# Turning the attention output in pieces between the stages of the routing, and scaling its first half inside the recurrence

## The chip, the cores and the metric

One core of one Trainium2 chip. The time is device microseconds of one launch. The kernel is written engine by engine: TensorE (PE: matmuls and transposes), VectorE (DVE), ScalarE (ACT), GpSimd (POOL) and SyncE (SP, which issues most transfers) each run a program of their own, in order, and meet by semaphores that are counted up by `then_inc` and waited for by `wait_ge`.

## The reference, cut to what matters

A block on 8 images of 256 tokens plus a class token (T = 257), 256 channels: a token mixer, then a gated delta-rule attention with 16 heads of 16, then a mixture of 8 experts, two for each token. All is float32.

```python
o, S = _delta_rule(q, k, v, beta)
o = o * jax.lax.rsqrt(jnp.mean(o * o, axis=-1, keepdims=True) + EPS) * o_norm_w
out = o.transpose(0, 2, 1, 3).reshape(b, l, HIDDEN) @ Wo.T
...
h = h + attention(_layernorm(h))
h = h + _L0_ffn_ref(_layernorm(h), Wg, W1, W2, W3)      # routing: scores, top 2 of 8, softmax
```

The change lies between `_delta_rule` and the routing: the norm of each head's output, its transposition, the product with `Wo`, the second layer norm, the scores and the top 2.

## The kernel before, in words

**The recurrence.** The 257 positions are 17 chunks of 16 (NC = 17, CH = 16), in two parts (`HALVES`): chunks 0 to 7 (NA = 8) and 8 to 16 (NB = 9). The 16 groups of half an image (G) lie as four sets of four (NS = 4). For each chunk c PE does `values(c)` (L1787 in the second part: 8 matmuls with the identity), `from_state(c)` (L1817: 64 matmuls with the state `SBD`), ACT copies the result from PSUM to `UO` in two halves (`updates_out`, L939, each counts `u_ready`), PE does `to_state(c)` (L1831: 64 matmuls, the first half after the first copy, the second after the second, then counts `b_done`), and in the second part DVE masks the new state out of PSUM in four instructions (`state_out`, L1353, each counts `s_ready`). These go round once for each chunk.

**The output norm.** Beside that, ACT squares a chunk's outputs (`squared`, L966) into one of two buffers `sqo` and DVE sums each head's squares (`squares_summed`, L1360) into `osum`. `squared(c, m)` waits until the sum number m - 2 is done, for its buffer. Step 8 has one square, each of the steps 9 to 16 two, its own and that of a chunk of the first part, so the 17 are done with step 16. In ACT's program the squares of step c stand between `updates_out(c)` and `updates_out(c + 1)`; in DVE's the sums of step c stand behind `state_out(c)`. Then, over all 544 values of a partition at once: DVE mean plus eps (L1371), ACT logarithm and exponential (L988, L990), three DVE steps that refine the root (L1374 to L1376), and eight multiplications of `UO` by it, two for each set s, after each pair of which `on_ready` counts (L1380). DVE then scales `Wo` by the norm's weights (L1384, `wo_ready`).

**The turning.** PE turns `UO` in 20 pieces, k = 0 to 19, five for each set: four transposes each, the fifth one (L1863), into the banks 2 and 3 of PSUM by turns, and ACT copies each piece to `oT` (L995, `ot_taken`). Only when all 20 are turned does PE go on. SP starts the loads of the expert weights W1 and W2 when the recurrence is done (L605), those of W3 when piece 14 is turned (L608).

**The stages.** Nine tiles b (two times 128 rows; the last has the 8 class tokens). PE's loop: `attn_out(b + 1)` (L1875, 8 matmuls into bank b % 2, counts `p_ready`), `score(b - 1)` (four transposes L1886, ACT's copy L1018, 8 matmuls L1894), `ranks(b - 2)` (small matmuls L1906 to L1909, banks 6 and 7 by turns). DVE's `stage(b)`: it waits for `p_ready`, adds the product to h (L1397), forms tile b's mean and variance (L1410, L1417, counts `var_ready`), normalizes tile b - 1 (L1085, counts `x2_ready`), takes the top two of tile b - 2 (to L1476, counts `hot_ready`) and the slots of tile b - 3 (to L1470, counts `slot_ready`). ACT makes the first estimate of each root between (`near_rsqrt`, L1004 and L1007). POOL sends each tile's rows to their experts' regions in four indirect transfers for each full tile, 34 in all (L745). SP fills the regions' ends with zeros once the counts are known (L614), waits for all transfers, and loads the first expert tile.

**The experts.** 40 tiles of 128 rows: PE L1933 and L1948, the same rhythm to the end; then the results are gathered, weighted and stored.

What gates a product with `Wo` today:

```python
def attn_out(b):
    pe.wait_ge(ot_taken, 5 * (b // 2 + 1) if b < B else 20)
    ge(pe, x2_ready, b - 1)
```

Of the kernel before, what the change touches and what calls it, by code (L numbers as in the profile page):

```python
# [10 lines left out]
ALU = mybir.AluOpType  # L11
# [4 lines left out]
P = 128  # L16
# [3 lines left out]
NH, HD = 16, C // 16  # L20
# [25 lines left out]
EPS = 1e-6  # L46

# [47 lines left out]
def vit_block(nc, x_ch, x_tok, cls_tok, tWq, tWk, tWv, tbq, tbk, tbv, w_bias, mask, out_w, out_b, ln_g, ln_b,  # L95
              aWq, aWk, aWv, aWb, aWo, conv_q, conv_k, conv_v, o_norm, Wg, W1, W2, W3, out):
    with ExitStack() as ctx:
# [674 lines left out]
        def _(act):  # L772
# [195 lines left out]

            weights_of(0, range(4))
# [17 lines left out]
            act.wait_ge(ov_ready, 1)  # L987
            nc.scalar.activation(oy, osum, ACT.Ln).then_inc(act_step, 1)  # L988
            act.wait_ge(act_step, 5)
            nc.scalar.activation(oy, oy, ACT.Exp, scale=-0.5).then_inc(ov_near, 1)  # L990
            for s in range(NS):
                for k in range(5 * s, 5 * s + 5):
                    c, n = 4 * (k % 5), min(4, NC - 4 * (k % 5))
                    act.wait_ge(ot_done, k + 1)
                    nc.scalar.copy(oT[:, 4 * s:4 * s + 4, c * CH:(c + n) * CH].rearrange("p j (c t) -> p c j t", t=CH),  # L995
                                   ps[:, 2 + k % 2, 0:n * P].rearrange("p (c j r) -> p c j r", c=n, j=4)[:, :, :, CH:]
                                   ).then_inc(ot_taken, 1)
# [13 lines left out]
            for n in range(B + 1):  # L1011
                if n < B:
# [7 lines left out]
                               ).then_inc(x2T_ready, 1)  # L1020
            act.wait_ge(gd_ready, 1)
# [45 lines left out]
        def _(dve):  # L1067
# [293 lines left out]

            for c in range(NA, NC):
# [6 lines left out]
            flat = [a.rearrange("p s c h -> p (s c h)") for a in (osum, oy, ot)]  # L1369
            dve.wait_ge(osum_ready, NC)  # L1370
            V.scalar_tensor_tensor(out=flat[0], in0=flat[0], scalar=1.0 / HD, in1=epsq[:, :], op0=ALU.mult, op1=ALU.add  # L1371
                                   ).then_inc(ov_ready, 1)
            dve.wait_ge(ov_near, 1)
            st.link(V.tensor_tensor(flat[2], flat[1], flat[1], ALU.mult))  # L1374
            st.link(V.scalar_tensor_tensor(out=flat[2], in0=flat[2], scalar=-0.5, in1=flat[0], op0=ALU.mult, op1=ALU.mult))
            st.link(V.scalar_tensor_tensor(out=flat[1], in0=flat[2], scalar=1.5, in1=flat[1], op0=ALU.add, op1=ALU.mult))  # L1376
            for s in range(NS):
                for p, (c, n) in enumerate(HALVES):
                    rows = UO[p][:, s].rearrange("p c (h d) -> p (c h) d", h=HG)
                    last = V.tensor_tensor(rows, rows, oy[:, s, c:c + n].rearrange("p c h -> p (c h)").unsqueeze(2)  # L1380
                                           .to_broadcast([P, n * HG, HD]), ALU.mult)
                last.then_inc(on_ready, 1)

            V.tensor_scalar(wo[:, :, :], wo[:, :, :], onw[:, 0:1], None, ALU.mult).then_inc(wo_ready, 1)  # L1384

            def stage(b):
# [47 lines left out]
                if w3:  # L1434
                    bank = ps[:, 6 + (b - 3) % 2, 0:(TT + 1) * E].rearrange("p (t e) -> p t e", e=E)
# [141 lines left out]
        def _(pe):  # L1577
# [278 lines left out]
            for k in range(20):  # L1856
                s = k // 5
                if k % 5 == 0:
                    pe.wait_ge(on_ready, s + 1)
# [164 lines left out]
```

## Time and profile before

| | |
|---|---|
| median of 3 runs | 784.83 us (780.66 to 786.85) |
| the profiled execution | 782.96 us |
| its span in the trace | 781.2 us |
| mean granted TensorE clock of the span | 0.831 |
| busy in the span | PE 572.8 us, DVE 444.5, ACT 305.2, POOL 148.6 |
| the second part's recurrence | 396 to 432 us of the span |
| norm, scaling and turning | 432 to 454 us |
| the stages with the routing, and the scatter | 454 to 524 us |
| the experts | 524 to 750 us |

Times in the views are microseconds from the start of the span; the profiled execution lies 1.8 us above its span, outside of it. A granted clock of 1.00 is 2.4 GHz, 0.50 is 1.2 GHz; a mean between them is a mixture of the two.

### The profile page before, as it was taken

Reading aid. Unit: us, or ns where it says so; the run is one execution under the profiler, and the core shown is the slowest. Engines: PE = TensorE matmul, PEld = TensorE weight load, DVE = VectorE, ACT = ScalarE, POOL = GpSimd, SP = SyncE. Lnnn points to the kernel's source line nnn. Section 1 sums busy time; section 2 is a strip of 40 time slices with the busy share of each in tenths; the row PEclk is TensorE's granted clock in tenths of the full one; section 3 lists DMA queues with packets and bytes.
Section 4 is the critical chain, followed back from the end, with each engine's and each line's share of the span. In section 5 each row is a group of like instructions: output and inputs, shape, how many; then the busy total and the mean of one; then the engine's idle time right before and its main releaser. Section 6 shows DMA issues by size and latency. Waiting matters only on the chain.

```text
span 781.2 us, 17132 instructions
## 1 busy us (share of the span) xinstructions
PE 572.8 (73%) x6204; PEld 408.8 (52%) x6205; DVE 444.5 (57%) x1099; ACT 305.2 (39%) x669; POOL 148.6 (19%) x181
## 2 busy tenths in 40 slices
PE   2787788876895401676888478619999999999940
PEld 1665566654775301464667466505565666666620
DVE  2488899986937999951855846732222222222216
ACT  1134688876651403753834321102222222222213
POOL 3222212211030000000800005741111111111112
PEclk9798999988885755855797687659999999999985
DMA  4201102211159873024030892231212121222227
GB/s 133 66 28 42 37 21 69 73 42 44 43 139 244 222 170 107 4 48 82 4 111 5 303 343 69 100 118 34 51 44 47 47 47 47 46 49 47 48 88 256
DMA packets 79871, 68.76 MB, mean 88 GB/s; under 512 B 36112, under 2 KB 69944, under 8 KB 79424
## 3 DMA queue, kind: packets, MB, share of 16 engines
q1 hardware_dynamic: 75200, 57.33, 27.1%
q0 software_dynamic: 3520, 9.49, 3.4%
q10 hardware_dynamic: 1088, 1.05, 0.5%
q8 instruction: 45, 0.74, 0.4%
q14 instruction: 18, 0.15, 0.1%
HBM read 39.60 MB, written 23.66 MB: 81 GB/s over the span
## 4 chain that ended last, share of the span: by engine, by line
PE 53%; DVE 25%; ACT 7%; issue 6%; DMA 4%; SPq 2%; POOL 2%; DVEq 0%; POOLq 0%; ACTq 0%
PE ps L1933 18%; PE ps L1948 9%; DVE arena L1241 5%; PE ps L1630 4%; DVE arena L1159 4%; PE ps L1875 3%; PE ps L1831 3%; ACT arena L463 2%; PE ps L1941 2%; DVE arena L1307 2%; PE ps L1599 2%; DVE arena L1111 2%; PE ps L1817 2%; PE ps L1608 2%; PE ps L1768 2%
## 5 line engine op out<-in xcount | busy, mean ns | idle before, releaser
L1933 PE MATMUL ps<-arena 128*128 x320 | 152.1, 599 | 17.9 <-DVE arena L1540 17.9
L1540 DVE STREAM_TRANSPOSE arena<-arena 128x256 f32<-128x256 f32 x40 | 17.8, 445 | 141.4 <-DMA arena<-expert_in 141.4
L1933 PEld LDWEIGHTS ps<-arena 128*128 128x128 f32 x320 | 58.4, 193 | 60.2 <-issue 58.3
L1948 PE MATMUL ps<-arena 128*128 x320 | 75.7, 379 | 0.8 <-ACT arena L1033 0.8
L753 POOL DMA_INDIRECT pair_out<-arena,pair_id x40 | 38.4, 960 | 197.5 <-ACT arena L1038 194.5
L1948 PEld LDWEIGHTS ps<-arena 128*128 128x128 f32 x320 | 60.7, 190 | 25.9 <-issue 19.6
L1159 DVE SCALAR_TENSOR_TENSOR arena<-arena,taps 128x257 f32<-128x257 f32 x144 | 64.0, 513 | 8.2 <-ACT arena L800 8.2
L1630 PE MATMUL ps<-arena 128*128 128x257 f32 x192 | 55.4, 435 | 11.7 <-ACT arena L789 5.5
L1038 ACT COPY arena<-ps 128x256 f32<-128x256 f32 x40 | 14.9, 372 | 112.9 <-PE ps L1948 112.9
L1768 PE MATMUL ps<-arena 64*32 64x128 f32 (+1 forms) x1088 | 20.8, 285 | 49.4 <-DMA arena<-arena 43.7
L1630 PEld LDWEIGHTS ps<-arena 128*128 128x128 f32 x192 | 39.1, 213 | 25.1 <-ACT arena L800 9.9
L1028 ACT ACTIVATE arena<-ps 128x512 f32<-128x512 f32 x40 | 23.9, 597 | 64.4 <-PE ps L1933 64.4
L1768 PEld LDWEIGHTS ps<-arena 64*32 64x32 f32 x1088 | 16.6, 120 | 53.1 <-DMA arena<-arena 43.9
L1241 DVE TENSOR_TENSOR arena<-arena 128x480 f32<-128x480 f32 (+28 forms) x62 | 43.2, 739 | 0.3
L1599 PE MATMUL ps<-arena 128*128 128x256 f32 x128 | 32.9, 415 | 10.3 <-POOL arena L707 10.3
L745 POOL DMA_INDIRECT expert_in<-arena,slot x34 | 33.2, 975 | 35.7 <-DVE slot L1470 27.2
L927 ACT ACTIVATE arena<-arena,minus 128x256 f32<-128x256 f32 x50 | 21.7, 511 | 39.5 <-issue 38.7
L732 POOL TENSOR_SCALAR arena<-arena,minus 128x256 f32<-128x256 f32 x9 | 8.9, 985 | 140.5 <-PE ps L1797 137.8
L1599 PEld LDWEIGHTS ps<-arena 128*128 128x128 f32 x128 | 26.1, 209 | 16.6 <-POOL arena L707 9.2
L463 ACT ACTIVATE arena<-arena,mask 128x512 f32<-128x512 f32 (+1 forms) x49 | 31.8, 736 | 0.0
L798 ACT COPY arena<-ps 128x257 f32<-128x257 f32 x48 | 17.8, 370 | 35.9 <-PE ps L1630 34.8
L1550 DVE TENSOR_TENSOR arena<-arena,ps 128x512 f32<-128x512 f32 x40 | 27.5, 688 | 7.2 <-PE ps L1933 6.3
(217 smaller groups left out, 1096.6 us busy)
## 6 DMA issues: line engine op xcount, KB each, us to landing
arena<-in_W SPq DMA_DIRECT2D x24, 512.0 KB, 9.1
arena<-expert_in SPq DMA_DIRECT2D x160, 32.0 KB, 1.7
arena<-pair_out SPq DMA_DIRECT2D x8, 512.0 KB, 6.8
gram<-arena SPq DMA_DIRECT2D x16, 144.0 KB, 3.8
arena<-gram SPq DMA_DIRECT2D x4, 576.0 KB, 10.3
arena<-arena SPq DMA_DIRECT2D x16, 144.0 KB
v_rows<-h SPq DMA_DIRECT2D x16, 136.0 KB, 10.1
h<-v_rows SPq DMA_DIRECT2D x4, 544.0 KB, 5.7
```

What stands on the lines that cost most here:

```text
L463: last = masked(out, k, mask8[:, r, 0:1], None, *how) if how else masked(out, k, mask8[:, r, 0:1])
L745: nc.gpsimd.indirect_dma_start(out=expert_in, out_offset=bass.IndirectOffsetOnAxis(ap=slot[0:rows, k, n:n + 1], axis=0), in_=x2[0:rows, n, ...
L753: nc.gpsimd.indirect_dma_start(out=pair_out, out_offset=bass.IndirectOffsetOnAxis(ap=pair_id[:, j.slot:j.slot + 1], axis=0), in_=ys[:, j.s ...
L1028: nc.scalar.activation(sil, ps[:, j.slot, :], ACT.Silu).then_inc(sil_ready, 1)
L1159: last = V.scalar_tensor_tensor(out=c, in0=pre[:, n, k:T + k], scalar=taps[:, n // 2, n % 2, k:k + 1], in1=c, op0=ALU.mult, op1=ALU.add)
L1241: return tmp, V.tensor_tensor(tmp, row.unsqueeze(1).to_broadcast([P, w, m, n]), YT[p][:, 0:w, :, col].unsqueeze(3).to_broadcast([P, w, m, ...
L1550: V.tensor_tensor(hid[:, j.slot, :], sil, ps[:, 2 + j.slot, :], ALU.mult).then_inc(hid_ready, 1)
L1599: last = mm(ndp[j][:, w, :], ekv[:, b.slot, s, w, j * P:(j + 1) * P], ew[:, s, :], start=(s == 0), stop=(s == 1))
L1630: last = mm(ps[0:rows, 6 + (b.slot + n) % 2, 0:T], lhsT, rhs[j], start=(j == 0), stop=(j == CJ - 1))
L1768: last = mm(ps[32 * j:32 * j + 32, 2 * (c % 2) + q, s * w:(s + 1) * w], Yc[p][half, s, j, c - c0, :], rows[half, 4 * s + j].rearrange("p r ...
L1933: last = mm(ps[:, bank + j.slot, :], xsT[:, j.slot, c * P:(c + 1) * P], w[:, ds(e, 1), c, :].rearrange("p o f -> p (o f)"), start=(c == 0) ...
L1948: last = mm(ps[:, 6, 0:C], hidT[:, j.slot, f * P:(f + 1) * P], w3[:, ds(e, 1), f, :].rearrange("p o c -> p (o c)"), start=(f == 0), stop=( ...
```

## The change

Six things are done.

1. The squares are dealt out otherwise: in each of the steps 8 to 11 three (its own and two of the first part), in the steps 12 to 16 one (`sums_in`, `sums_to`).
2. The first part's mean, root and refinement come at the end of step 11 and in step 12 (`means(0)`, `output_near(0)`, `factors(0)`), over 256 values, and its four multiplications one in each of the steps 12 to 15 (`outputs_scaled(0, s)`). After step 16 only the second part is left: 288 values, four multiplications. The scaling of `Wo` moves ahead of the last refinement.
3. PE turns only the pieces 0 to 9 ahead of the stages. The pieces 10 to 14 come after `ranks` in the loop's step 1, 15 and 16 in step 2, 17 and 18 in step 3, 19 in step 4 (`OUT_TURNS`). ACT copies them at the end of its own steps 0 to 3.
4. Pieces go to the banks 6 and 7 by turns, from 15 on to bank 7 alone, and from 16 on each waits for the copy of the piece ahead of it. `ranks` uses bank 6 alone.
5. `attn_out(b)` no longer waits for `x2_ready` (the normalized tile b - 1), but for the variance of tile b - 2, and `score` no longer for all 20 pieces.
6. SP's wait for piece 14 ahead of the loads of W3 is unchanged, and that piece now comes in the loop's step 1.

```diff
+OUT_TURNS = {1: range(10, 15), 2: (15, 16), 3: (17, 18), 4: (19,)}
+def sums_in(c):
+    if c < NA + 4:
+        return (c, 2 * (c - NA), 2 * (c - NA) + 1)
+    return (c,)
+def sums_to(c):
+    return sum(len(sums_in(n)) for n in range(NA, c))
...
+            def output_near(p):                       # ACT
+                c, n = HALVES[p]
+                act.wait_ge(ov_ready, p + 1)
+                nc.scalar.activation(oy[:, :, c:c + n, :], osum[:, :, c:c + n, :], ACT.Ln).then_inc(act_step, 1)
+                act.wait_ge(act_step, 5 + p)
+                nc.scalar.activation(oy[:, :, c:c + n, :], oy[:, :, c:c + n, :], ACT.Exp, scale=-0.5
+                                     ).then_inc(ov_near, 1)
...
             for c in range(NA, NC):
                 updates_out(c)
                 act.wait_ge(u_ready, 2 * c + 2)
-                squared(c, max(2 * (c - NB) + 1, 0))
-                if c >= NB:
-                    squared(c - NB, 2 * (c - NB) + 2)
+                for m, n in enumerate(sums_in(c)):
+                    squared(n, sums_to(c) + m)
+                if c == NA + 4:
+                    output_near(0)
+            output_near(1)
...
+                for k in OUT_TURNS.get(n + 1, ()):    # ACT, after its copy of x2T in step n
+                    turned_taken(k)
...
             for c in range(NA, NC):                   # DVE
                 if c < NC - 1:
                     state_out(c)
-                squares_summed(c, max(2 * (c - NB) + 1, 0))
-                if c >= NB:
-                    squares_summed(c - NB, 2 * (c - NB) + 2)
+                for m in range(len(sums_in(c))):
+                    squares_summed(sums_in(c)[m], sums_to(c) + m)
+                if c == NA + 3:
+                    means(0)
+                if c == NA + 4:
+                    factors(0)
+                if NA + 4 <= c < NA + 4 + NS:
+                    outputs_scaled(0, c - NA - 4)
+            means(1)
+            V.tensor_scalar(wo[:, :, :], wo[:, :, :], onw[:, 0:1], None, ALU.mult).then_inc(wo_ready, 1)
+            factors(1)
             for s in range(NS):
+                outputs_scaled(1, s).then_inc(on_ready, 1)
...
+            def turned_out(k):                        # PE
                 s = k // 5
-                if k % 5 == 0:
-                    pe.wait_ge(on_ready, s + 1)
+                pe.wait_ge(on_ready, s + 1)
                 if k >= 2:
-                    pe.wait_ge(ot_taken, k - 1)
+                    pe.wait_ge(ot_taken, k - 1 if k < 16 else k)
+                bank = 6 + k % 2 if k < 15 else 7
...
             def attn_out(b):
                 pe.wait_ge(ot_taken, 5 * (b // 2 + 1) if b < B else 20)
-                ge(pe, x2_ready, b - 1)
+                if b >= 2:
+                    pe.wait_ge(var_ready, 2 * B + b)
...
             def score(b):
                 pe.wait_ge(x2_ready, b + 1)
-                pe.wait_ge(ot_taken, 20)
...
             def ranks(b):
                 pe.wait_ge(hot_ready, b + 1)
-                ge(pe, place_ready, 2 * b - 2)
-                bank = ps[:, 6 + b % 2, 0:(TT + 1) * E]
+                if b:
+                    pe.wait_ge(place_ready, 2 * b)
+                else:
+                    pe.wait_ge(ot_taken, 15)
+                bank = ps[:, 6, 0:(TT + 1) * E]
...
+            for k in range(10):
+                turned_out(k)
             pe.wait_ge(wo_ready, 1)
             attn_out(0)
             for b in range(B + 3):
                 if b < B:
                     attn_out(b + 1)
                 if 1 <= b <= B + 1:
                     score(b - 1)
                 if b >= 2:
                     ranks(b - 2)
+                for k in OUT_TURNS.get(b, ()):
+                    turned_out(k)
```

## Rows read from the trace of the kernel before

**Rows 1.** Windows: length, busy us of PE, PEld, DVE, ACT, POOL, clock, DMA share, GB/s
```profile
400.00:418.00 18.00, 14.24 (x665) 11.77 (x669) 12.42 (x29) 8.34 (x19) 0.00 (x0) 1.00 0.02 5
...
452.00:454.00 2.00, 1.95 (x16) 1.46 (x14) 0.00 (x0) 1.40 (x4) 0.00 (x0) 1.00 1.05 384
454.00:474.00 20.00, 14.89 (x67) 11.93 (x66) 11.92 (x66) 3.45 (x12) 0.00 (x0) 0.82 0.75 243
474.00:520.00 46.00, 24.98 (x148) 19.28 (x146) 31.61 (x202) 7.57 (x19) 33.17 (x34) 0.65 0.33 116
```

**Rows 2.** Timeline, steps 8 and 12: start, length, engine, line, operation, [idle before <- releaser]
```profile
400.01 1.42 DVE L1353 TENSOR_TENSOR arena<-ps,mask 128x256 f32<-128x256 f32 x4 [4.98 <-PE ps L1831]
...
414.62 1.42 DVE L1353 TENSOR_TENSOR arena<-ps,mask 128x256 f32<-128x256 f32 x4 [0.92 <-PE ps L1831]
```

**Rows 3.** Chain of waits in the second part's steps: start, length, what
```profile
402.82 0.49 PE ps L1831 x32
...
404.76 0.78 issue
...
418.37 1.81 issue
```

**Rows 4.** Groups by line and form, 396 to 455: count, busy us, mean ns, idle
```profile
L1360 DVE TENSOR_REDUCE arena<-arena 128x32 f32<-128x512 f32 x17 | 10.8, 675 | 1.6 <-ACT arena L966 1.6
L966 ACT ACTIVATE arena<-arena 128x512 f32<-128x512 f32 x17 | 9.8, 623 | 0.3
...
L939 ACT COPY arena<-ps 128x256 f32<-128x256 f32 x18 | 6.5, 372 | 23.2 <-PE ps L1817 23.0
...
L1380 DVE TENSOR_TENSOR arena<-arena 128x1152 f32<-128x1152 f32 x4 | 5.4, 1352 | 0.0
...
L1374 DVE TENSOR_TENSOR arena<-arena 128x544 f32<-128x544 f32 x1 | 0.7, 726 | 1.4 <-ACT arena L990 1.4
```

**Rows 5.** Timeline, from the last step to the scaling
```profile
431.84 0.81 ACT L939 COPY arena<-ps 128x256 f32<-128x256 f32 x2 [2.44 <-PE ps L1817]
...
439.06 9.71 DVE L1380 TENSOR_TENSOR arena<-arena 128x1024 f32<-128x1024 f32 x8
```

**Rows 6.** Timeline of PE: turning, then the first two products
```profile
441.62 3.89 PE L1863 MATMUL ps<-ident,arena 128*128 128x128 f32 x17 [9.38 <-DVE arena L1380]
...
445.84 2.72 PE L1863 MATMUL ps<-ident,arena 128*128 128x128 f32 x17 [0.34 <-ACT arena L995]
...
453.87 3.63 PE L1875 MATMUL ps<-wo,arena 128*128 128x256 f32 x16
```

**Rows 7.** Timeline of PE in the stages: two products, and one score
```profile
460.40 3.39 PE L1875 MATMUL ps<-wo,arena 128*128 128x256 f32 x8 [2.91 <-DVE arena L1085]
...
466.50 3.56 PE L1875 MATMUL ps<-wo,arena 128*128 128x256 f32 x8 [0.54 <-DVE arena L1085]
...
480.31 0.60 PE L1886 MATMUL ps<-ident,arena 128*128 128x128 f32 x4
481.58 1.06 PE L1894 MATMUL ps<-wg,arena 128*128 128x8 f32 x8 [0.67 <-ACT arena L1018]
```

**Rows 8.** Timeline of DVE in the stages 0, 1 and 3
```profile
455.88 0.69 DVE L1397 TENSOR_TENSOR h<-h,ps 128x512 f32<-128x512 f32 x1 [6.61 <-PE ps L1875]
...
457.67 0.17 DVE L1427 TENSOR_SCALAR var_eps<-mv 128x2 f32<-128x2 f32 x1
...
459.55 0.70 DVE L1085 TENSOR_SCALAR arena<-h,mv,rstd 128x256 f32<-128x256 f32 x2
...
473.69 0.16 DVE L1470 CAST slot<-slotf 128x4 uint32<-128x4 f32 x1
```

**Rows 9.** Timeline of POOL: first and fifth transfer of the scatter
```profile
474.16 1.24 POOL L745 DMA_INDIRECT expert_in<-arena,slot  x1 [24.55 <-DVE slot L1470]
...
479.92 0.95 POOL L745 DMA_INDIRECT expert_in<-arena,slot  x1 [0.72 <-DVE slot L1470]
```

**Rows 10.** Chain of waits at the end of the scatter
```profile
517.63 2.02 DMA expert_in<-arena,slot
```

More of the change, by code:

```diff
@@ L982, in _, with turned_taken @@
                 act.wait_ge(u_ready, 2 * c + 2)
-                squared(c, max(2 * (c - NB) + 1, 0))
-                if c >= NB:
-                    squared(c - NB, 2 * (c - NB) + 2)
[L987 to L997, printed above, removed]
+                for m, n in enumerate(sums_in(c)):
[3 more added lines that the diff above has]
+            output_near(1)
+            def turned_taken(k):
+                s, c, n = k // 5, 4 * (k % 5), min(4, NC - 4 * (k % 5))
+                act.wait_ge(ot_done, k + 1)
+                nc.scalar.copy(oT[:, 4 * s:4 * s + 4, c * CH:(c + n) * CH].rearrange("p j (c t) -> p c j t", t=CH),
+                               ps[:, 6 + k % 2 if k < 15 else 7, 0:n * P].rearrange("p (c j r) -> p c j r", c=n, j=4)[:, :, :, CH:]
+                               ).then_inc(ot_taken, 1)
+            for k in range(10):
+                turned_taken(k)
             def near_rsqrt(b):
@@ L1360, in squares_summed, with means, factors, outputs_scaled @@
                 V.tensor_reduce(osum[:, :, c, :], sqo[m % 2], AX, ALU.add).then_inc(osum_ready, 1)
+            def means(p):
+                c, n = HALVES[p]
+                dve.wait_ge(osum_ready, sums_to(NA + 4) if p == 0 else NC)
+                o = osum[:, :, c:c + n, :].rearrange("p s c h -> p s (c h)")
+                V.scalar_tensor_tensor(out=o, in0=o, scalar=1.0 / HD,
+                                       in1=epsq[:, :].rearrange("p (s c h) -> p s c h", s=NS, c=NC)[:, :, c:c + n, :]
+                                       .rearrange("p s c h -> p s (c h)"),
+                                       op0=ALU.mult, op1=ALU.add).then_inc(ov_ready, 1)
+            def factors(p):
+                c, n = HALVES[p]
+                o, y, t = (a[:, :, c:c + n, :].rearrange("p s c h -> p s (c h)") for a in (osum, oy, ot))
+                dve.wait_ge(ov_near, p + 1)
+                st.link(V.tensor_tensor(t, y, y, ALU.mult))
+                st.link(V.scalar_tensor_tensor(out=t, in0=t, scalar=-0.5, in1=o, op0=ALU.mult, op1=ALU.mult))
+                st.link(V.scalar_tensor_tensor(out=y, in0=t, scalar=1.5, in1=y, op0=ALU.add, op1=ALU.mult))
+            def outputs_scaled(p, s):
+                c, n = HALVES[p]
+                rows = UO[p][:, s].rearrange("p c (h d) -> p (c h) d", h=HG)
+                return V.tensor_tensor(rows, rows, oy[:, s, c:c + n].rearrange("p c h -> p (c h)").unsqueeze(2)
+                                       .to_broadcast([P, n * HG, HD]), ALU.mult)
             for c in range(NA, NC):
@@ L1434, in stage @@
                 if w3:
[L1435 removed]
+                    bank = ps[:, 6, 0:(TT + 1) * E].rearrange("p (t e) -> p t e", e=E)
                     dve.wait_ge(rank_ready, b - 2)
@@ L1910, in ranks @@
                 last.then_inc(rank_ready, 1)
+            for k in range(10):
+                turned_out(k)
             pe.wait_ge(wo_ready, 1)
```

21 lines of the change are left out of this document (4 added, 17 removed).

## The prediction

> **What bounds the kernel now.** I read the chain of waits first and cut it by stretch. From 524 us to the end PE has the experts back to back, and the change touches nothing there. What it touches lies between 396 and 524 us, and there I read the timelines engine by engine.
>
> In the recurrence's second part PE, ACT and DVE go round once a chunk. From the first `state_out` of step 8 to that of step 12 four rounds take 14.61 us, 3.65 each [rows 2], at the full clock [rows 1]. The reader is to see that none of the three engines is full: PE is busy 14.24 of 18 us, DVE 12.42, ACT 8.34. The chain shows why: in each of these rounds PE stands for 0.3 to 0.8 us on "issue", that is on nothing the profile names, and once for 1.81 us [rows 3]. So a small delay on ACT or DVE may vanish in those stops.
>
> After step 16 all engines wait for one chain on DVE and ACT, from the last copy at 431.84 us to the last of the eight scalings, which end at 448.8 [rows 5]. PE starts turning at 441.62, when the first set is scaled, ten pieces take it until 448.56, and the first product starts at 453.87 [rows 6].
>
> In the stages PE's third product waits 2.91 us for DVE's normalized tile, later ones about 0.5 [rows 7]. What matters more is POOL: it idles until the first tile's slots are written at 473.85 (473.69 + 0.16) [rows 8], and from then on its queue is nearly full. Its 34 transfers start between 474.16 and 517.63 [rows 9, 10]; only three times does it wait visibly longer than its usual 0.30 us, by 0.72 [rows 9] and two like it: 1.2 us too much in all. That makes a pace of (43.47 - 1.2) / 33 = 1.28 us, 5.1 for a tile. The chain leaves the stages by the last scatter's landing [rows 10]. So the stretch is worth two numbers: when the first slots come, and how much POOL starves after that.
>
> **Three squares in a step.** ACT's third square needs a buffer that is free only when DVE has summed the step's first, and that sum stands behind `state_out`; and the next chunk's copies stand behind the third square in ACT's program. So a round of these steps can't be shorter than this loop: `state_out` 1.42 [rows 2], sum 0.67, square 0.62, two copies 0.74 [rows 4], second half of `to_state` 0.49 [rows 3], less 0.1 where the sum overlaps, and four hand-overs of about 0.04: 4.0 us against 3.65. Over four rounds that is +1.4 us. It costs nothing if PE's stops shrink by as much, above all the one of 1.81 us that follows. The other bound: in step 12 DVE has `state_out` 1.42, one sum 0.67, three refinements over 256 values (0.44 each, from 0.73 for 544 and 1.35 for 1152 [rows 4]) and a scaling of about 1.2 (eight ninths of 1.35), 4.6 us, 1.0 more than a round; +2.4 in all. I take +1.4, because the third square hangs on a wait and not on an average. The steps 13 to 15 (1.42 + 0.67 + 1.2 = 3.3 us of DVE) fit into a round.
>
> **From step 16 to the turning.** New, from a last copy that ends at 432.65 + 1.4 = 434.05: square 0.63, sum 0.71 (the second square and sum are gone), mean over 288 values 0.50, logarithm and exponential 0.85 (the scaling of `Wo` lies under them), three refinements 1.42, first scaling 1.35 [rows 4], hand-overs 0.1: 439.6. The first set was ready at 441.6 [rows 6]: -2.0. The others follow every 1.3 us, faster than PE turns them.
>
> **The first ten pieces** keep their 6.94 us (441.62 to 448.56 [rows 6]): they end at 446.55. The first product follows there and not at 453.87: -7.3. The other ten pieces, 5.3 us at this place, come later on.
>
> **To the first slots.** The products 0 and 1 take 3.63 us [rows 6], to 450.2. Product 2 needs the variance of tile 0, which comes 1.8 us after the start of stage 0 (455.88 to just before 457.67 [rows 8]), at 450.15; it ends at 452.0, and the 2.9 us wait is gone. `score(0)` needs tile 0 normalized, 4.37 us after stage 0 begins (to 459.55 + 0.70 [rows 8]): 448.4 + 4.4 = 452.8. A score takes 2.33 us (480.31 to 481.58 + 1.06 [rows 7]): 455.1. Then the pieces 10 to 14, 2.72 us as in the second five [rows 6], 457.8; product 3, 459.6. DVE's stage 3 takes 3.78 us from a product's end to its slots (466.50 + 3.56 to 473.85 [rows 7, 8]): 463.4, with every product at the full clock, 10.4 us before 473.85.
>
> That clock it won't have throughout. The clock falls to half after PE stood, as behind the 2.91 us wait: the eight matmuls take 3.39 there and 3.56 behind the next one, against 1.8 [rows 6, 7]. The window 454 to 474 has a mean of 0.82 [rows 1], 36% of the time at half. The new order has one standstill of 0.8 us ahead of `score(0)` and one of 0.65 in each score; I put a quarter of the time at half (mean 0.875, between none and the 36%). The 11.6 us of PE's work grow by 1.7: slots at 465.1, **-8.75**.
>
> **How much POOL starves.** A step of PE's loop without a wait is a product 1.81, a score 2.33 (1.66 of it busy) and the small rank matmuls, estimated at 0.27, a quarter of the score's eight, and hand-overs: 4.5 at the full clock, 5.0 with a quarter at half. The steps 2 and 3 get two pieces each: 2 x 0.64, and between them the wait for ACT's copy, 0.45, since both use bank 7. They last 6.95 against the 5.1 that POOL needs: it starves 1.85 twice, some 0.1 in step 4, then hardly. Less the 1.2 of before: **+2.5** (+1.0 at the full clock, +4.0 at the 36%). SP's zero fills follow the last slots and slip as much as the stages do, so they come near to the scatter's end; 0.2 for that. POOL's first transfers may meet the loads of W3, which now start with piece 14, at about 458 instead of 451: the first of before took 1.24 against 0.95 [rows 9], so at most four times 0.3 us; I take nothing, since it is a queue with slack where the wait is.
>
> Sum: -8.75 + 2.7 = -6.1 us. Against the profiled execution's 782.96 us this is **776.9 us**; that execution lies 1.9 us below the median of the three runs, whose own spread is 6 us. About 1% (7.8 us) is what a measurement of this kernel can tell from no change, and the forecast is just under it.
>
> By bounds: the recurrence at 0 and the full clock give -10.6 (-10.4 - 1.4 + 1.2), the recurrence at +2.4 and the 36% give -2.7 (-7.9 + 1.0 + 4.2).
>
> **A rule that speaks against it.** PE's clock was at half when the turning began (the first five pieces took 3.89 us, the second 2.72) and full in the window 452 to 454, where PE had done little but transposes since 441.62 [rows 1, 6]. The Trainium skill says under "TensorE: Matmul & The Clock Gate", Part 4, that transposes on TensorE don't count as busy for the clock gate in the way matmuls do. By it the pieces moved between the products would leave PE at 1.2 GHz there, and the time would be that of the second rival; without it, the sum above stands. This trace disagrees with the page.
>
> **Rivals.** *First, the recurrence gives nothing up and the clock stays high.* PE's stops in the rounds come at even distances (one ends at 405.54, the fourth after it at 420.18, 3.66 apart [rows 3]), as if something outside the chain paced them; then the longer ACT loop hides in them. With PE denser in the stages, at the full clock: the bound above, -10.6, so 772.4. Against it: the third square's wait stands in every one of four rounds.
>
> *Second, the stages become PE's and at half clock.* The mechanism: PE must do the ten pieces in the very steps whose slots POOL waits for. For it: 474 to 520 has a mean clock of 0.65 [rows 1], though the last third of it has little work for PE. The point: with mean clock x the first slots come 11.6 (1/x - 1) us later than 463.4, and a step lasts 3.74/x + 0.76, in steps 2 and 3 1.28/x + 0.45 more. Gain and loss balance at x = 0.75; at 0.64 it is 1% slower; at 0.60 +11 us, 794. Against it: PE loses its waits, and the stretch in question starts behind unbroken work.
>
> *Third, it doesn't do what it says for the time.* The slots come earlier, but POOL's transfers stretch: it starves in the steps 2 and 3 and is slowed by the loads of W3, or the zero fills come last. Clock as before (slots -7.9, starving and fills +4.2), recurrence 1.0 above my value, transfers +1.2: -1.5, 781.5.
>
> **Chances.** The forecast 0.52, between -2.7 and -9; the first rival 0.20; the second 0.10; the third 0.18. Of the forecast's share 0.18 lies beyond -7.8 and goes to faster with the first rival: 0.38. Slower by over 1% is the second rival below x = 0.64, 0.08. The rest, 0.54, is within 1%. The range 771 to 783 leaves out the second rival and the far end of the first.
>
> **What would show it.** Right: `state_out` of step 12 some 16 us after that of step 8, PE's stops smaller; the first product at 446 to 447; the third product without a wait; the first slots near 465; POOL waiting about 2 us twice, after its fourth and eighth transfer; its last transfer at 511 to 512; the experts' part unchanged. Wrong: rounds of 3.65 with three squares (the loop isn't bound); a mean clock under 0.8 between 446 and 465; a fifth POOL transfer more than 8 us after the first; the chain leaving the stages by the zero fills or by the loads of W3.

## The result, and the profile after

The kernel after takes 771.09 us (median of 5 runs, 770.24 to 775.21), the kernel before 782.69, measured beside it (5 runs, 780.66 to 786.85): a ratio of 0.9856, with a 95% interval of 0.9818 to 0.9894, so 11.6 us or 1.4% less. The forecast was 776.9 with a range of 771 to 783; 771.09 lies 0.1 us inside its low end, and next to the first rival's 772.4.

The profiled execution of the kernel after took 775.21 us, 4 more than its median. Its step 8 begins at 404.28 us, 4.3 later than before's [rows 2], although nothing ahead of it was changed; over the twelve profiled executions with the same code ahead of it (all but that of `e8_stops`) this start lies between 397.07 and 404.28. Stretches are therefore counted from step 8's first `state_out`, and each kernel was profiled a second time. In us, with both executions where there are two:

| stretch | before | after |
|---|---|---|
| step 8's first `state_out` to the last copy of the recurrence | 32.64, 30.37 | 30.38, 29.61 |
| to the first transpose of the turning | 8.97, 8.97 | 5.81, 5.81 |
| to the first product with `Wo` | 12.25, 12.49 | 7.07, 6.80 |
| to POOL's first transfer | 20.29, 20.31 | 17.41, 17.41 |
| to POOL's last transfer | 43.47, 45.17 | 44.36, 45.08 |
| to the experts' first matmul | 6.73, 6.79 | 6.91, 6.80 |
| to the end | 256.84, 257.99 | 257.18, 256.52 |
| sum | 381.19, 382.09 | 369.12, 368.03 |

The sums differ by 13.1 us, the medians by 11.6. The gain is made in the second to fourth rows. Windows of the kernel after (the recurrence, the stages up to the first transfer, the scatter; the clock is the number ahead of the DMA share), to be read against [rows 1]:

```profile
404.28:434.66 30.38, 23.89 (x1024) 20.45 (x1023) 26.49 (x56) 14.83 (x33) 0.00 (x0) 0.89 0.02 5
447.54:464.95 17.41, 14.42 (x89) 11.66 (x89) 11.84 (x66) 5.04 (x17) 0.00 (x0) 1.00 0.88 310
464.95:509.31 44.36, 22.54 (x160) 18.07 (x158) 30.89 (x202) 9.10 (x25) 32.88 (x33) 0.74 0.53 181
```

From the first product to the first transfer the mean clock is 1.00, where it was 0.82 before (454 to 474 in [rows 1]). PE's timeline of the kernel after, to be read against [rows 6, 7]:

```profile
440.47 3.89 PE L1911 MATMUL ps<-ident,arena 128*128 128x128 f32 x17 [6.26 <-DVE arena L1412]
444.70 2.94 PE L1911 MATMUL ps<-ident,arena 128*128 128x128 f32 x17 [0.34 <-ACT arena L1017]
447.54 3.69 PE L1924 MATMUL ps<-wo,arena 128*128 128x256 f32 x16
451.52 1.97 PE L1924 MATMUL ps<-wo,arena 128*128 128x256 f32 x8 [0.29 <-DVE mv L1464]
454.05 0.66 PE L1934 MATMUL ps<-ident,arena 128*128 128x128 f32 x4 [0.57 <-DVE arena L1112]
...
456.30 2.67 PE L1911 MATMUL ps<-ident,arena 128*128 128x128 f32 x17
458.88 1.97 PE L1924 MATMUL ps<-wo,arena 128*128 128x256 f32 x8
...
464.65 1.89 PE L1924 MATMUL ps<-wo,arena 128*128 128x256 f32 x8
...
470.34 1.89 PE L1924 MATMUL ps<-wo,arena 128*128 128x256 f32 x8
```

The turning again begins at half clock (3.89 us for the first five pieces, as in [rows 6]); then come the products 0 and 1 at 447.54, and product 2 after 0.29 us of waiting instead of 2.91 [rows 7]. It takes 1.97 us instead of 3.39. The pieces 10 to 14 (456.30) take 2.67.

POOL's timeline of the kernel after, the first transfer of each of the first four tiles, and the end of the scatter in the chain of waits:

```profile
464.95 1.24 POOL L760 DMA_INDIRECT expert_in<-arena,slot  x1 [20.08 <-DVE slot L1517]
...
470.69 0.96 POOL L760 DMA_INDIRECT expert_in<-arena,slot  x1 [0.69 <-DVE slot L1517]
...
476.32 0.96 POOL L760 DMA_INDIRECT expert_in<-arena,slot  x1 [0.88 <-DVE slot L1517]
...
482.01 0.96 POOL L760 DMA_INDIRECT expert_in<-arena,slot  x1 [0.77 <-DVE slot L1517]
```
```profile
509.31 2.01 DMA expert_in<-arena,slot
```

The first transfer starts 9.2 us earlier than in [rows 9], in an execution whose recurrence began 4.3 later. POOL waits for slots three times, 0.69, 0.88 and 0.77 us (0.68, 0.88 and 1.60 in the second execution), where the forecast had 2 us twice. The scatter ends as in [rows 10], by a landing of 2.01 us, and the experts' stretch is unchanged.

### The profile page after: what moved, and what is told of

Same layout as the page of the kernel before. It is cut to its first block, busy times and chain, and to the rows that moved or that the text cites. A ratio compares the mean times of both kernels' runs of the same rounds, so it can differ in the third digit from the quotient of the medians.

```text
span 773.4 us, 17154 instructions
## 1 busy us (share of the span) xinstructions
PE 560.4 (72%) x6204; PEld 400.3 (52%) x6205; DVE 444.6 (57%) x1103; ACT 305.1 (39%) x671; POOL 149.0 (19%) x181
## 4 chain that ended last, share of the span: by engine, by line
PE 51%; DVE 20%; ACT 8%; issue 6%; DMA 5%; POOL 4%; SPq 2%; ACTq 2%; DVEq 0%; POOLq 0%
PE ps L1988 18%; PE ps L2003 9%; PE ps L1677 5%; DVE arena L1186 4%; DVE arena L1268 3%; POOL expert_in L760 3%; PE ps L1878 3%; ACT arena L478 2%; PE ps L1996 2%; ACTq L916 2%; PE ps L1655 2%; PE ps L1646 2%; PE ps L1756 1%; PE ps L1864 1%; PE ps L1911 1%
## 5 line engine op out<-in xcount | busy, mean ns | idle before, releaser
L1815 PE MATMUL ps<-arena 64*32 64x128 f32 (+1 forms) x1088 | 20.3, 277 | 53.5 <-DMA arena<-arena 47.5
L1646 PE MATMUL ps<-arena 128*128 128x256 f32 x128 | 31.3, 401 | 9.9 <-POOL arena L722 9.9
```

What stands on the lines that cost most here:

```text
L1646: last = mm(ndp[j][:, w, :], ekv[:, b.slot, s, w, j * P:(j + 1) * P], ew[:, s, :], start=(s == 0), stop=(s == 1))
L1815: last = mm(ps[32 * j:32 * j + 32, 2 * (c % 2) + q, s * w:(s + 1) * w], Yc[p][half, s, j, c - c0, :], rows[half, 4 * s + j].rearrange("p r ...
```

## The experiments

### Both kernels once more: `before_again`, `after_again`

No edit. They are here for the spread of each stretch, and for the place of PE's stops.

> The kernel of before once more, for its profile alone. In the two traces at hand the first masked state of step 8 stands at 400.0 us (before) and 404.3 us (after), though nothing ahead of it differs; and TensorE's clock falls to half at 418.4 us in the one, at 424.7 us in the other. If both are chance of one execution, this trace shows another pair of times; if they belong to the kernels, it shows 400.0 and 418.4 again, with the stop of 1.8 us between to_state(13) and values(14).

> The changed kernel once more, ratio 0.985. If the later start of step 8 in its first trace was chance, the steps begin near 400 us here; the stretch from the first masked state of step 8 to the landing of the last scatter stays at 107 us whichever it is. If the recurrence's gain (30.4 us from that masked state to the last copy, against 32.6) is chance of the clock, it is 32 to 34 us here.

Measured: before 781.62 (one run); after 772.51 (4 runs), ratio 0.9849 [0.9789, 0.9909]. The table above has the stretches. The rows from the last copy to the first transfer repeat within 0.3 us; the recurrence (32.64 and 30.37 for the same code), the scatter (43.47 and 45.17) and the experts (1.2 apart) don't. So 2 us in one of these is no evidence by itself.

### Part one alone, twice: `e1_norm`, `e1_again`

The kernel before, with the squares dealt out anew and the first part's norm and scaling moved into the steps; turning, waits and stages as before.

```diff
-                squared(c, max(2 * (c - NB) + 1, 0))
-                if c >= NB:
-                    squared(c - NB, 2 * (c - NB) + 2)
+                for m, n in enumerate(sums_in(c)):
+                    squared(n, sums_to(c) + m)
+                if c == NA + 4:
+                    output_near(0)
```

> Part one alone: squares three in a step, the first part's root and scaling inside the steps, all 20 pieces still turned ahead of the stages and all waits of the stages as before. By the prediction the recurrence loses 1.4 us and the tail gains 3.4: -2 us, ratio 0.9975. Rival, from the first trace of after: the recurrence itself gains 2.3 us as well, by a shorter stretch at half clock: -5.5 us, ratio 0.993.

> Part one alone (e1_norm) once more. Its stretches in the trace gave -3.2 us (last copy to first scaled set), while its time was 0.9898, -8 us, with an interval of 3 us to both sides. If the rest was chance, the ratio here is nearer to 0.995, and the stretches are as before: 5.8 us to the first turning, 12.3 to the first product, 20.3 to the first scatter. If it is real, some stretch of its trace must be shorter by 4 us.

Measured: 776.86 (5 runs), 0.9898 [0.9861, 0.9935]; again 777.16 (10 runs), 0.9929 [0.9891, 0.9967]. From the last copy to the turning 5.74 and 5.80 instead of 8.97, all else of the table as before; the recurrence 33.46 at a mean clock of 0.80 and 30.41 at 0.94. What follows: part one is worth the 3.2 us behind the recurrence. The two ratios stand for 8.0 and 5.6 us; the second's interval reaches down to 2.6, the first's only to 5.1, and no stretch shows what would be beyond the 3.2 but the recurrence, which moves by 3 us with its clock. That part one is worth more than 3.2 us is therefore not shown.

### Part two alone: `e2_stages`

The kernel before with the pieces between the stages, the relaxed wait, the banks and ACT's order of the change; norm and squares as before, only `Wo` scaled a little earlier.

```diff
-            for k in range(20):
+            for k in range(10):
+                turned_out(k)
...
+                for k in OUT_TURNS.get(b, ()):
+                    turned_out(k)
```

> Part two alone: squares, roots and scalings as before (the scaling of Wo is moved ahead of the refinement), pieces 0 to 9 ahead of the stages, the rest between them, the relaxed waits. From the traces: turning -5.2, first slots -2.9, POOL's starving +0.9: -7.2 us, ratio 0.991. If the gain of the stages needs the steps' gain (the clock arriving high), it is less than -5.

Measured: 777.37 (4 runs), 0.9913 [0.988, 0.9946]. Last copy to turning 8.98, as before; to the first product 7.20; to the first transfer 17.41 at a clock of 1.00; to the last one 46.32. So the clock in the stages comes from part two and needs nothing of part one.

### The third buffer: `e3_three`

The kernel after with three buffers for squares, so that the third square of a step no longer waits for the first sum.

```diff
-        sqo = [cut(43520 + 512 * n, [NS, HG, HD]) for n in range(2)]
+        sqo = [cut(at, [NS, HG, HD]) for at in (43520, 44032, TAIL + 1024)]
...
-                if m >= 2:
-                    act.wait_ge(osum_ready, m - 1)
+                if m >= 3:
+                    act.wait_ge(osum_ready, m - 2)
```

> The changed kernel with a third buffer of squares, so that the third square of a step waits for the step before and no longer for this step's first sum. Traces so far: with three squares and two buffers the rounds of steps 8 to 11 take 3.94 us each (15.75 to 15.98 for four) against 3.42 to 3.87 (14.6 to 14.9). If the ring of square, sum and copy is what sets 3.94, the four rounds come back to 14.6 to 14.9. Whether the whole gets faster by that 1.1 us is another matter: PE's stops on nothing visible, at even distances of instructions, return when the rounds get short, and the whole stretch from step 8 to the last copy was 30.4 and 29.6 us with the ring and 32.6, 30.4 and 30.7 without. By the ring's theory -1.1 us against the changed kernel; by the rival (PE's own pace and the clock set the stretch) 0.

Measured: 771.5 (4 runs), 0.9853 [0.9812, 0.9895], the time of the kernel after. The timeline of the kernel after, DVE and ACT, shows the loop of the forecast: rounds of 3.94 us, and ACT's third square waiting for DVE's sum in each:

```profile
404.28 1.42 DVE L1380 TENSOR_TENSOR arena<-ps,mask 128x256 f32<-128x256 f32 x4 [5.25 <-PE ps L1878]
...
408.22 1.42 DVE L1380 TENSOR_TENSOR arena<-ps,mask 128x256 f32<-128x256 f32 x4 [0.54 <-PE ps L1878]
...
410.26 0.63 ACT L981 ACTIVATE arena<-arena 128x512 f32<-128x512 f32 x1 [1.59 <-DVE arena L1387]
...
412.16 1.42 DVE L1380 TENSOR_TENSOR arena<-ps,mask 128x256 f32<-128x256 f32 x4 [0.55 <-PE ps L1878]
```

With the third buffer the four rounds take 14.65 us again, before's 14.61, in place of 15.75. And nothing is gained: from step 8 to the last copy 30.63, against 30.38. PE's timelines say why. The last stop on "issue" ahead of step 14, first in the kernel before's second execution, then in the kernel after, then with three buffers:

```profile
417.43 1.26 PE L1787 MATMUL ps<-arena,ident 128*128 128x128 f32 x8 [1.53 <-issue]
```
```profile
424.18 1.53 PE L1834 MATMUL ps<-arena,ident 128*128 128x128 f32 x8 [1.25 <-issue]
```
```profile
418.14 1.33 PE L1834 MATMUL ps<-arena,ident 128*128 128x128 f32 x8 [1.81 <-issue]
```

From step 8's first `state_out` to that matmul it is 19.62 (and 20.17 in the first execution) before, 19.90 (and 19.66 in the second) after, 19.89 with three buffers. Rounds of 3.65 only arrive earlier at the same stop. What sets the stop is the next experiment's question.

### What PE stops for: `e8_stops`

The kernel before, with 32 small matmuls ahead of the second part's steps; they write a bank of PSUM that is overwritten later, and change nothing else.

```diff
                     pe.wait_ge(vu_ready, NB)
+                    for _ in range(32):
+                        mm(ps[:, 3, 0:E], ident[:, :], wg[:, 0, :], start=True, stop=True)
                     state_back()
```

> The kernel of before with 32 small matmuls (8 columns) more on PE just ahead of the second part's steps; their result is overwritten. PE's stops on nothing visible came after every 128 matmuls: after 32 of from_state(9), 24 of from_state(10), 16, 8, none, in every kernel with this code. If they are tied to the place in PE's program, they stand 32 matmuls earlier: ahead of from_state(9), then 8 matmuls earlier each round, in values and to_state. If they are tied to time or to the data's waits, they stay at 32, 24, 16. The time itself is 3 to 4 us longer for the added matmuls.

Measured: 799.21 (one run), some 16 us more where 3 to 4 were expected; the added matmuls alone took 11.75 us, as 64 recorded instructions at a mean clock of 0.60. So the time says nothing here. The places do. PE's timeline of the kernel before, where a stop shows as a break in a row of 64:

```profile
400.86 0.46 PE L1817 MATMUL ps<-arena 64*32 64x64 f32 x32
401.81 0.46 PE L1817 MATMUL ps<-arena 64*32 64x64 f32 x32 [0.50 <-DVE arena L1353]
...
404.33 0.43 PE L1817 MATMUL ps<-arena 64*32 64x64 f32 x24
405.54 0.66 PE L1817 MATMUL ps<-arena 64*32 64x64 f32 x40 [0.78 <-issue]
...
416.45 0.86 PE L1817 MATMUL ps<-arena 64*32 64x64 f32 x64 [0.79 <-DVE arena L1353]
...
420.18 1.22 PE L1787 MATMUL ps<-arena,ident 128*128 128x128 f32 x4 [1.81 <-issue]
```

and of the kernel with the added matmuls:

```profile
416.65 0.49 PE L1831 MATMUL ps<-arena 16*64 16x64 f32 x32
417.49 0.49 PE L1831 MATMUL ps<-arena 16*64 16x64 f32 x32 [0.34 <-issue]
...
420.00 0.46 PE L1831 MATMUL ps<-arena 16*64 16x64 f32 x24
420.94 0.71 PE L1831 MATMUL ps<-arena 16*64 16x64 f32 x40 [0.48 <-issue]
...
423.68 0.38 PE L1831 MATMUL ps<-arena 16*64 16x64 f32 x16 [0.15 <-ACT arena L939]
424.94 0.78 PE L1831 MATMUL ps<-arena 16*64 16x64 f32 x48 [0.89 <-issue]
```

Before, `from_state` breaks after 32 and 24 of its 64, and in the next two steps after 16 and 8, eight earlier each time. A step has 8 + 64 + 64 = 136 matmuls, so the stops are 128 apart, the fifth falls ahead of `from_state` of step 13 (416.45) and the sixth ahead of step 14. For three of them the view names DVE, but its `state_out` had ended 0.4 to 0.6 us earlier (at 401.43, 408.72 and 416.04), and they keep the distance like the others. With 64 instructions more the breaks have gone over to `to_state`, after 32, 24 and 16 of its 64: 64 of 128 on. (The expectation had 32, one instruction for each matmul.) So a stop belongs to a place in PE's program, not to a wait. Between the ends of the first and the last stop PE ran this (window of the kernel before, then the rest of the recurrence):

```profile
401.81:420.18 18.37, 13.30 (x640) 10.98 (x641) 12.38 (x30) 8.87 (x20) 0.00 (x0) 0.97 0.02 4
420.18:432.65 12.47, 12.01 (x344) 10.38 (x344) 6.03 (x14) 4.53 (x10) 0.00 (x0) 0.50 0.02 5
```

640 matmuls are five times 128, 3.67 us for each. Measured the same way, from the end of the first stop to the matmuls of step 14, it is 3.51 to 3.73 us in the twelve executions. The profile has a queue of its own for instructions, which brought 45 packets and 0.74 MB in the whole span, 16 KB each. The DMA view of the same time, 400 to 424 in 40 slices of 0.6 us, first before, then (404 to 428) after:

```profile
GB/s 0 0 0 0 27 0 0 0 0 0 0 27 0 0 0 0 0 27 0 0 0 0 0 27 0 0 0 0 0 27 0 0 0 0 0 27 0 0 0 0
...
q8 instruction: 6, 0.10, 1.8%
```
```profile
GB/s 27 0 0 0 0 27 0 0 0 0 0 27 0 0 0 0 27 0 0 0 0 0 0 27 0 0 14 0 0 0 27 0 0 0 14 27 0 0 0 0
...
q8 instruction: 6, 0.10, 1.6%
```

Nearly alone in these windows, the packets of this queue (27 in a slice; the 14s and the first 27 of the second view are of other queues) come every 3.3 to 4.2 us, on average 3.7 before and 3.6 after. In finer slices each of the kernel before lands 1.0 to 1.2 us behind the end of a stop (402.85 behind 401.81, 406.65 behind 405.54, and so on), and the next stop ends 2.4 to 2.7 us after it. The Trainium skill says under "Advanced Engine Details and Errata", Sequencer and Instruction Queues (ISA Cache), that instructions are kept in lines of 16 KB, 256 instructions each. The trace agrees: a packet of 16 KB for 128 matmuls and their 128 weight loads.

The reading that fits all this: PE's program itself comes at some 3.5 to 3.7 us for 128 matmuls, which is 3.7 to 4.0 for a step of 136. Rounds of 3.65 outrun it and pay in stops, rounds of 3.94 fit it: in the kernel after the stops of the steps 10 to 12 are gone (none in PE's timeline between 406.08 and 424.18, only waits for ACT). The last one was 1.81, 1.53, 1.53 and 1.53 us in the four executions with the old squares; with the new ones and two buffers it was 1.25 and 0.78 in the kernel after, and 1.81, 1.25, 1.53, 1.25 and none in the other five, so it shrank on average (1.6 to 1.1) and not each time. That the place goes with the count of instructions is shown. That the refill sets the pace is not shown: it is read from the packets' times, and no run changed the refill alone. A cost that PE pays at each 128th matmul whatever its refill does would leave the stops at the same places.

### The wait alone: `e7_wait_only`, and the wait put back: `e4_wait`

The kernel before with nothing but the relaxed wait, and the kernel after with nothing but the old one:

```diff
             def attn_out(b):                    # e7_wait_only, against before
-                ge(pe, x2_ready, b - 1)
+                if b >= 2:
+                    pe.wait_ge(var_ready, 2 * B + b)
```

> The kernel of before with one line changed: product b waits for the variance of tile b - 2 and no longer for the normalized tile. Everything else as before. Put back in the changed kernel this wait cost 5.7 us at the first slots (2.6 for the wait, 3.0 since TensorE then ran the next products, a score and five pieces at half clock) and 2 us in POOL's starving. If that holds in the old order too: first product to first scatter 16.5 us instead of 20.3, first to last scatter 42 to 43 instead of 43.5 to 45.2: -5.5 us, ratio 0.993. The rival, the price of the prediction's own step (2.3 us of waiting alone): ratio 0.997.

> The changed kernel with the product's old wait put back (product b waits for the normalized tile b - 2 as before, not for its variance). The prediction's step gave the relaxed wait the third product's 2.9 us; put back, that product starts at stage 1's normalized tile, 2.5 us later, and the score behind it, so the first slots come 2.3 us or so later (+1.8 from the product, rather than the wait alone). Rival: the pieces between the stages fill the wait and it costs under 0.5 us.

Measured: the wait alone gives 776.3 (10 runs), 0.9918 [0.988, 0.9957]. The old wait in the kernel after gives 777.67 (10 runs), 0.9928 [0.9897, 0.996], some 6 us more than the kernel after. The expectation for it, 2.3 us at the first slots, had left out the clock and was short. From the first product to the first transfer 16.08 instead of 20.3 with the wait gone, and 23.06 instead of 17.41 with it back. PE's timeline with the old wait in the kernel after:

```profile
453.46 2.57 PE L1923 MATMUL ps<-wo,arena 128*128 128x256 f32 x8 [2.91 <-DVE arena L1112]
455.82 1.06 PE L1933 MATMUL ps<-ident,arena 128*128 128x128 f32 x4
457.56 1.87 PE L1941 MATMUL ps<-wg,arena 128*128 128x8 f32 x8 [0.68 <-ACT arena L1043]
459.29 3.87 PE L1911 MATMUL ps<-ident,arena 128*128 128x128 f32 x17
462.95 2.87 PE L1923 MATMUL ps<-wo,arena 128*128 128x256 f32 x8
```
```profile
446.86:469.92 23.06, 18.25 (x89) 15.41 (x89) 12.02 (x66) 4.92 (x17) 0.00 (x0) 0.78 0.72 249
```

The third product waits its 2.91 us, and then the clock is low: 2.57 for the product (1.97 in the kernel after), 1.06 for the four transposes (0.66), 1.87 for the score (1.06), 3.87 for the five pieces (2.67), 2.87 for product 3 (1.97). These five lose 3.9 us, of which some hides in waits; the stretch loses 5.65, of which 2.6 is the wait itself (2.91 less 0.29) and 3.0 what the clock took. The mean of the window is 0.78. POOL then waits 2.54, 1.60 and 0.97 us, near to the 2 us twice that the forecast had for the kernel after, and its transfers take 46.61 us. And of the wait taken from the kernel before:

```profile
455.07 1.97 PE L1876 MATMUL ps<-wo,arena 128*128 128x256 f32 x8 [0.28 <-DVE mv L1417]
```
```profile
451.16:467.24 16.08, 13.87 (x70) 11.07 (x70) 11.93 (x66) 3.58 (x12) 0.00 (x0) 0.89 0.94 307
```

The wait is 0.28, the product 1.97 instead of 3.39 [rows 7], the clock 0.89 instead of 0.82.

### All pieces ahead: `e5_ahead`

The kernel after, with all 20 pieces turned ahead of the first product; the relaxed wait stays.

```diff
-OUT_TURNS = {1: range(10, 15), 2: (15, 16), 3: (17, 18), 4: (19,)}
+OUT_TURNS = {}
...
-            for k in range(10):
+            for k in range(20):
                 turned_out(k)
```

> The changed kernel with all 20 pieces turned ahead of the stages again (banks 6 and 7 by turns), all relaxed waits kept. Splitting moved 5.3 us of turning away from the first product and put 2.7 us of it ahead of the first slots: by that +2.6 us at the first slots; the starving of POOL in the steps 2 and 3 goes, -1.2: together +1.4 us. Rival: the transposes between the products are what holds TensorE's clock at 1.00 from 450 to 475 us; without them the clock falls in the stages as before (0.75 to 0.83), the first slots come another 2 us later, and it is +3.5 us.

Measured: 771.0 (4 runs), 0.9837 [0.9799, 0.9875]: the kernel after's time, with an interval of 3 us to each side. The turning ahead takes 12.32 us instead of 7.07, but the first transfer follows 16.47 after the first product instead of 17.41, and the last 42.29 after that instead of 44.36 and 45.08: 71.1 in the three stretches against 68.8 and 69.3. The clock of the stages is 0.90, between the 0.82 before and the 1.00 after. Its timeline shows where it was lost, in the fourth product, which stands right behind the first score; the kernel after has five pieces between the two, and there this product takes 1.97 us (458.88):

```profile
454.61 3.62 PE L1924 MATMUL ps<-wo,arena 128*128 128x256 f32 x8
```

So the rival of the expectation came in part: without the pieces the clock falls once, which costs 1.65 us ahead of the first slots. `e7_wait_only` has the same row (3.19 us at 459.86, clock 0.89). What follows: the relaxed wait takes away the long standstill, and the pieces between hold the clock at 1.00. Turning in pieces is worth 2 us by the stretches, which the times are too coarse to confirm or to rule out. What it wins at the front it pays back inside the loop and at POOL, which without it never waits for slots. The part of the change that carries most of the stages' gain is one line, the wait.

### A version that goes further: `e6_early`

In the kernel after PE stands idle for 6.26 us ahead of the turning (its first row above), while the first part of `UO` is scaled since step 15. Eight of the 20 pieces need only that part. This kernel turns them right behind step 16, into the banks 4 to 7, under the second part's norm; three more ahead of the first product, the others in the steps 0 to 4.

```diff
+ORDER = (0, 1, 5, 6, 10, 11, 15, 16, 2, 3, 4, 7, 8, 9, 12, 13, 14, 17, 18, 19)
+OUT_TURNS = {0: (11, 12, 13), 1: (14, 15, 16), 2: (17,), 3: (18,), 4: (19,)}
+def bank_of(i):
+    return 4 + i % 4 if i < 8 else 6 + i % 2 if i < 17 else 7
...
-            sp.wait_ge(ot_done, 15)
+            sp.wait_ge(ot_done, 8)
...
-                pe.wait_ge(on_ready, s + 1)
+                pe.wait_ge(oz_ready if i < 8 else on_ready, s + 1)
```

`oz_ready` counts the first part's scalings; ACT copies three of the early pieces ahead of its `output_near(1)`, the others behind it.

> A new version: the eight pieces that hold only chunks of the first part (scaled in steps 12 to 15) are turned right after step 16, in banks 4 to 7, while DVE and ACT work on the second part's norm and PE would stand 5.8 us; then the three pieces left of set 0, the first product, the second, and the sets 1 to 3 after the stages 0 to 4; W3 loads when the eight are turned. By the traces: first product 1.6 us after the first scaled set of the second part instead of 7.1 (-5.2), the pieces ahead of the first slots 2 x 1.44 instead of 2.7 us, POOL hardly starves (-0.9). First slots 5 to 6 us earlier than in the changed kernel, -6 us in all: ratio to before 0.977. Rival: ACT's copies get in the way of the logarithm and exponential, +1 us on that chain, and the clock falls to half in the stages: -3 us.

Measured: 765.48 (5 runs, 760.91 to 767.0; the profiled one is the 760.91), 0.9772 [0.9738, 0.9806], faster than both kernels. PE's and POOL's timelines:

```profile
426.54 3.27 PE L1922 MATMUL ps<-ident,arena 128*128 128x128 f32 x28
...
434.80 5.20 PE L1935 MATMUL ps<-wo,arena 128*128 128x256 f32 x16 [0.39 <-ACT arena L1023]
...
441.72 1.99 PE L1935 MATMUL ps<-wo,arena 128*128 128x256 f32 x8 [0.30 <-ACT arena L1023]
```
```profile
453.12 1.24 POOL L766 DMA_INDIRECT expert_in<-arena,slot  x1 [15.82 <-DVE slot L1528]
...
495.73 0.85 POOL L766 DMA_INDIRECT expert_in<-arena,slot  x1 [0.31 <-issue]
```

Turning starts at 426.54, 0.55 us ahead of the last copy's end at 427.09, instead of 5.81 after it; the first product is at 434.80, at first at half clock (5.20 us for two, against 3.69). From step 8 to the first transfer it is 55.9 us, against 60.7 and 59.6 in the kernel after. POOL never starves from there on: 34 transfers in 42.61 us, 1.29 apart. That their number is the next bound is concluded from this, and no run changed it.

## Why the prediction was right or wrong

Right in direction, and right about which stretches change; 5.8 us short in size, so that the result lies in the range by 0.1 us. For the forecast's own path, 776.9 with a chance of 0.52, that is luck. What came is the first rival, 772.4 with a chance of 0.20: the recurrence gives nothing up, and the clock stays high in the stages. The terms, one by one:

- **Squares: the term of +1.4 fails.** The rounds did lengthen as worked out, to 3.94 (forecast 4.0). DVE's work made step 12 itself 4.44 us long (420.03 to 424.47, the forecast's other bound had 4.6), but PE stood on its stop until 424.18 meanwhile and did not wait for it visibly. But the sum took the whole lengthening as lost, and the text had named the condition under which none of it is: "It costs nothing if PE's stops shrink by as much". They did by about as much: with three buffers the rounds came back to 14.65 and the place of step 14 did not move (`e3_three`). That was the first rival's mechanism ("as if something outside the chain paced them"). From step 8 to the matmuls of step 14 it is 19.35 to 20.17 us in the four profiles with the old squares (mean 19.8), 19.66 to 20.99 in seven with the new (mean 20.1): 0.3 us of the 1.4, and less than the spread. What varies more is what follows: in the same 344 matmuls, 12.47 us at a mean clock of 0.50 in the kernel before and 9.95 at 1.00 in `after_again`, whichever way the squares are dealt. The 1.5 us by which the recurrence's row differs in the table is within that spread.
- **Last copy to turning:** 5.55 us forecast, 5.81 measured (before 8.97).
- **Turning to first product:** 6.94 forecast, 7.07 and 6.80 measured.
- **First product to first slots: mis-sized by the clock.** The forecast was 18.55 us with "a quarter of the time at half (mean 0.875)"; at the full clock its own working gives 16.85. Measured: 17.10 (from 447.54 to the cast of the slots at 464.48, and 0.16 for it), with a clock of 1.00. The steps' order and lengths were right, within 0.25 us; the share of half clock was wrong. It had been taken over from a stretch in which a standstill of 2.9 us stands, and that was the very standstill that the change removes. `e4_wait` shows the tie: with it back the clock is 0.78. `e5_ahead` shows the pieces' part in it: without them between the products it is 0.90, near to the forecast's 0.875.
- **POOL's starving: mis-sized, +2.5 forecast, +0.4 measured** (the scatter's row, means of two executions, whose own spread is larger). Two causes. The full clock: steps with two pieces lasted 5.77 and 5.69 us (458.88 to 464.65 to 470.34), not 6.95. And a plain step is 4.1 us (4.12 in `e5_ahead`), where 4.5 was estimated. POOL's three waits are 2.3 us less three times the usual 0.30: 1.4 (2.3 in the second execution), against 1.1 (2.8) before; the prediction's 1.2 for before should read 1.1.
- **Experts, zero fills, loads of W3:** unchanged, +0.1 to the experts' first matmul.

In sum -3.2 - 5.4 - 2.9 + 0.4 + 0.1 = -11.0, and the medians say -11.6. The steps of the prediction that fell short are thus three: the squares' cost (1.4 us that did not come), the clock ahead of the first slots (1.4) and POOL's starving (2.1). The second rival (stages at half clock) did not come: the clock was 1.00 with 17 and then 8 transposes between the products, and lower without them (`e5_ahead`). The Trainium skill's rule behind it ("TensorE: Matmul & The Clock Gate", Part 4: transposes don't count as busy for the gate in the way matmuls do) does not hold for this kernel by these rows. The third (slots earlier, but transfers stretched) did not come either.

Of the change's parts, the relaxed wait carries about 6 us (`e7_wait_only`, `e4_wait`), the early norm 3 by its stretch (`e1_norm`), the pieces 0 to 2 (`e5_ahead`). The parts' sum and the whole agree within what the times can tell, about 3 us.

## What to carry to other kernels

A long wait on PE costs itself and the slow clock after it: here 2.6 us of standstill cost another 3.0, so when a change removes a standstill, the clock of the stretch behind it must not be taken over from the profile before. A gain is to be followed up to the queue that works in order behind it (here POOL's 34 transfers at 1.27 us): only its start and its gaps count. Work whose data are ready early can be done while its engine would only wait for the chain of other engines; that gave `e6_early` some 6 us more.

## What the runs showed of the hardware

- PE's program arrives as a stream: one packet of 16 KB for 128 matmuls and their 128 weight loads, in this recurrence of small matmuls every 3.5 to 3.7 us on average (27 to 29 ns for each matmul). Beside it stand stops on "issue" of 0.2 to 1.8 us, at places 128 matmuls apart; that the stream causes them is the likely reading and not shown. In the experts' part, with 717 matmuls in the 200 us from 540 to 740 of the kernel before, PE is busy throughout, and this queue brought 2 packets.
- The 32 float32 matmuls of `e8_stops` are 64 instructions in the profile, and by the stops' places 64 in PE's program too.
- Code that is the same up to step 8 reached it between 397.07 and 404.28 us in the twelve profiled executions, and the same last 344 matmuls of the recurrence took 9.95 to 12.47 us by the clock they were granted. A difference of 2 to 4 us between single profiles of two kernels can be this alone.
